# Row sums of the softmax brought into row layout by two transfers over memory instead of TensorE products

## The edit

The sums no longer go through TensorE. One transfer writes four rows of `sumT` (one of each head) to a small buffer in memory, a second reads them back with positions on the partitions: 128 partitions x 16 values of 4 bytes. `turn_sums` on SyncE issues both; it waits for VectorE's copy, and between the two transfers for the first to land. `attn_mix` waits for the second. `rsum` has two buffers, the bank count falls by one fill per group, the turning of st 0 stands in SyncE's group 6 ahead of `turn_sums`, that of st 1 to 3 in group 7 ahead of `turn_sums`, and the late store of the batch before stands behind the first stacking.

```diff
@@ -145,7 +149,7 @@
-        rsum = sb("a_rsum", [P, 4 * NS])
+        rsum = sb("a_rsum", [P, 2, 4 * NS])
...
@@ -270,6 +277,13 @@
             for st in range(NS):
                 turn(0, first_halves(st), st)
 
+            def turn_sums(n, copied):
+
+                sp.wait_ge(freed, copied)
+                sp.dma_start(head_sums[n % 2], sumT[0:P:DH, :]).then_inc(sums_out, 16)
+                sp.wait_ge(sums_out, 16 * (n + 1))
+                sp.dma_start(rsum[:, n % 2, :], head_sums[n % 2].rearrange("j (s p) -> p (j s)", p=P), allow_slow_non_contiguous=True).then_inc(sums_in[n % 2], 16)
+
             def half_of(rows, part):
 
                 return rows.rearrange("(t p) d -> p t d", p=P)[:, :, part * (D // 2):(part + 1) * (D // 2)]
...
@@ -292,7 +306,6 @@
                     load_rows(b + 1)
                 if has_prev:
                     load_residual(b, 0, has_prev)
-                    store(b - 1, 1)
 
                 for n in range(5):
                     if n == 3 and not has_prev:
...
@@ -313,21 +326,26 @@
                             dst, mid, last = qs[:, 8 * (n - 1) + j:8 * (n - 1) + j + 5:4, :], lo, hi
                         for at, half in ((0, hi), (DH, mid), (2 * DH, last)):
                             sp.dma_start(dst[at:at + DH], half).then_inc(stacked[n % 2], 16)
+                    if n == 0 and has_prev:
+                        store(b - 1, 1)
                     if n == 2:
                         load_residual(b, 1, has_prev)
                 for g in range(NG):
-                    if g == 7 and has_next:
-                        sp.wait_ge(pr_filled, (b + 1) * 12)
-                        turn(b + 1, halves_of[0], 0)
                     sp.wait_ge(freed, b * FILLS + AT["rows", g])
                     sp.dma_start(qs[3 * DH:3 * DH + 1, 4 * g:4 * g + 4, :], mrow[:, g % 2, :]).then_inc(ms_in[g % 2], 16)
                     if g == 7 and has_next:
                         for st in range(1, NS):
                             turn(b + 1, halves_of[st % 2], st)
+                    if g == 6 and has_next:
+                        sp.wait_ge(pr_filled, (b + 1) * 12)
+                        turn(b + 1, halves_of[0], 0)
+                    if g > 0:
+                        turn_sums(b * NG + g - 1, b * FILLS + AT["sums", g - 1])
                     if g == 6:
                         store(b, 0)
                     if not has_next and 2 <= g < 2 + TOE_AHEAD:
                         copy_toeplitz(sp, k_pad, toeplitz, toe_done, g - 2)
+                turn_sums(b * NG + NG - 1, b * FILLS + AT["sums", NG - 1])
 
             for b in range(nb):
                 batch(b, b > 0, b + 1 < nb)
...
@@ -446,14 +464,8 @@
                     nc.tensor.matmul(bank[0:16, 0:P], maxima[:, g % 2, :, :].rearrange("p j s -> p (j s)"), ident[:, :],
                                      start=True, stop=True).then_inc(filled, 1)
 
-                def out_transposes(n, copied, f, step=1):
-
-                    pe.wait_ge(freed, copied)
-                    bank = fill(f)
-                    for st in range(NS):
-
-                        m = nc.tensor.matmul(bank[:, 4 * st:4 * st + 4], sumT[:, st * P:(st + 1) * P], ident[:, 0:P:DH], start=True, stop=True)
-                    m.then_inc(filled, 1)
+                def out_transposes(n, f, step=1):
+
                     pe.wait_ge(oT_done, n + 1)
                     bank = fill(f)
                     for st in range(NS):
...
@@ -556,13 +568,12 @@
...
                             summed(g - 1)
-                            copied = f.now()
                         if t == 3 and g > 0:
-                            out_transposes(b * NG + g - 1, copied, f)
+                            out_transposes(b * NG + g - 1, f)
                 summed(NG - 1)
-                    out_transposes(b * NG + NG - 1, f.now(), f)
+                    out_transposes(b * NG + NG - 1, f)
...
@@ -735,20 +746,24 @@
                         dve.wait_ge(ms_in[g % 2], 16 * (b * 4))
                     nc.vector.tensor_scalar(mrow[:, g % 2, :], bank[0:16, 0:P], -1.0 / (QK_S * QK_S), None, ALU.mult).then_inc(freed, 1)
 
-                def attn_mix(g, n, f, step=1):
-
-                    bank = bank_ready(f)
-                    nc.vector.reciprocal(rsum[:, :], bank[:, 0:4 * NS]).then_inc(freed, 1)
-                    dve.wait_ge(freed, f.now())
+                def attn_mix(g, b_of, f, step=1):
+
+                    n = b_of * NG + g
+                    dve.wait_ge(sums_in[g % 2], 16 * (b_of * (NG // 2) + g // 2 + 1))
+                    part = rsum[:, g % 2, :]
+                    nc.vector.reciprocal(part, part).then_inc(rsum_step, 1)
+                    dve.wait_ge(rsum_step, n + 1)
                     bank = bank_ready(f)
                     wait(dve, x1_done, n)
                     if f is batch_fills and g == 0:
                         dve.wait_ge(sq_done, 8 * (b + 1))
-                    nc.vector.tensor_tensor(mixed.rearrange("p (h d) -> p h d", d=DH), bank[:, :].rearrange("p (h d) -> p h d", d=DH),
-                                            rsum[:, :].unsqueeze(2).to_broadcast([P, 4 * NS, DH]), ALU.mult).then_inc(freed, step)
-
-                def copy_sums():
+                    nc.vector.tensor_tensor(mixed.rearrange("p (s j d) -> p s j d", s=NS, d=DH),
+                                            bank[:, :].rearrange("p (s j d) -> p s j d", s=NS, d=DH),
+                                            part.rearrange("p (j s) -> p s j", s=NS).unsqueeze(3).to_broadcast([P, NS, 4, DH]), ALU.mult).then_inc(freed, step)
+
+                def copy_sums(n):
                     bank = bank_ready()
+                    wait(dve, sums_out, 16 * n)
                     nc.vector.tensor_copy(sumT[:, :], bank[:, :]).then_inc(freed, 1)
 
                 def side(job):
...
@@ -811,15 +826,15 @@
...
-                            copy_sums()
+                            copy_sums(b * NG + g - 1)
-                            attn_mix(g - 1, b * NG + g - 1, f)
+                            attn_mix(g - 1, b, f)
-                copy_sums()
+                copy_sums(b * NG + NG - 1)
-                    attn_mix(NG - 1, (b + 1) * NG - 1, f)
+                    attn_mix(NG - 1, b, f)
...
@@ -1652,6 +1667,7 @@
+    head_sums = nc.dram_tensor("head_sums", [2, 4, S], F32).ap()
```

More of the change, by code:

```diff
@@ L107, in fill_plan @@
             at["am3"] = n
-            n += (t == SUM_AT and g > 0) + 2 * (t == 3 and g > 0)
+            if t == SUM_AT and g > 0:
+                n += 1
+                at["sums", g - 1] = n
+            n += t == 3 and g > 0
             at["out", g - 1] = n
-    at["all"] = at["out", NG - 1] = n + 3
+    at["sums", NG - 1] = n + 1
+    at["all"] = at["out", NG - 1] = n + 2
     return at
@@ L121, with attention_phase @@
 CHUNKS = [4, 0, 1, 2, 3, 5]
-def attention_phase(nc, x, W_T, memory, memory_norm, memory_weight, k, ident, ident_in, k_pad, toeplitz, toe_done, x1, nb):
+def attention_phase(nc, x, W_T, memory, memory_norm, memory_weight, k, ident, ident_in, k_pad, toeplitz, toe_done, head_sums, x1, nb):
     with ExitStack() as ctx:
@@ L186, in attention_phase @@
         mem_in = sem("a_mem_in")
+        sums_out = sem("a_sums_out")
+        sums_in = [sem(f"a_sums_in{i}") for i in range(2)]
+        rsum_step = sem("a_rsum_step")
         k_in = sem("a_k_in")
@@ L213, in attention_phase @@
         SKIP = FILLS - AT["all"]
-        TAIL = 2 + SKIP
+        TAIL = 1 + SKIP
         HIS = 2 + 8
@@ L499, in batch @@
                     if stage == "k0" and has_prev:
-                        out_transposes(b * NG - 1, b * FILLS - TAIL, Count(b * FILLS - TAIL, -TAIL), 1 + SKIP)
+                        out_transposes(b * NG - 1, Count(b * FILLS - TAIL, -TAIL), 1 + SKIP)
                 def scores(g, t, pair):
@@ L653, in batch @@
                         if t == 3 and g > 0:
-                            f.n += 2
+                            f.n += 1
                             out_end = f.now()
@@ L801, in batch @@
                     if stage == "k0" and has_prev:
-                        attn_mix(NG - 1, b * NG - 1, Count(b * FILLS - TAIL, -TAIL), 1 + SKIP)
+                        attn_mix(NG - 1, b - 1, Count(b * FILLS - TAIL, -TAIL), 1 + SKIP)
                 for g in range(NG):
@@ L1664, in decoder_layer @@
         toe_done = [toe_done0, toe_done1, toe_done2, toe_done3]
-        attention_phase(nc, x, W_T, memory, memory_norm, memory_weight, k, ident, ident_in, k_pad, toeplitz, toe_done, x1, B)
+        attention_phase(nc, x, W_T, memory, memory_norm, memory_weight, k, ident, ident_in, k_pad, toeplitz, toe_done, head_sums, x1, B)
         with (
```

## The program it belongs to

```python
q, k, v = x @ Wq.T, x @ Wk.T, x @ Wv.T            # x is layer-normalised
scores = jnp.einsum('bsqhd,bthd->bqhst', qh, kh) * scale     # 4 x 8 heads of 32
probs  = jax.nn.softmax(scores, axis=-1)
a_dot  = jnp.einsum('bqhst,bthd->bsqhd', probs, vh)
a_mem  = sigma_q @ memory / (sigma_q @ memory_norm)
out    = a_dot * (1.0 - w) + a_mem * w
```

## Where the time went without the edit

| what | value |
|---|---|
| median of 3 runs | 6654.9 us (6651.34 to 6656.62) |
| the profiled execution's own time | 6652.04 us |
| its span in the trace | 6650.2 us |
| TensorE busy | 6487.5 us (98%) |
| VectorE busy | 5304.7 us (80%) |
| GpSimd busy | 3565.3 us (54%) |
| ScalarE busy | 2848.5 us (43%) |
| transfer queue q1, share of 16 engines | 27.5% |

### Profiler output for the unedited kernel

One profiled execution on the slowest core, in us unless ns is written; L12 is line 12 of the kernel. 1 busy time (PEld: TensorE's weight loads), 2 busy tenths in 40 slices (PEclk: granted clock), 3 DMA queues, 4 the chain that ended last, 5 costly groups with the idle time before them and its releaser, 6 DMA issues. The chain is left out here.

```text
span 6650.2 us, 99378 instructions
## 1 busy us (share of the span) xinstructions
PE 6487.5 (98%) x34052; PEld 2958.5 (44%) x34052; DVE 5304.7 (80%) x6956; ACT 2848.5 (43%) x3697; POOL 3565.3 (54%) x1883
## 2 busy tenths in 40 slices
PE   7999999999999999999799999999999999999899
PEld 3444444434444434444344444444444444444344
DVE  6667766667766667766699999999999999998787
ACT  3344433344433344434544444444444444444111
POOL 2455444455444455444567667666666766766000
PEclk9999999999999999999899999999999999999999
DMA  4222122221122221122222222222222222222677
GB/s 119 75 66 55 42 64 75 75 66 53 44 64 75 75 66 51 47 64 66 62 85 79 73 86 80 71 86 81 79 77 85 79 73 86 80 71 78 152 186 174
DMA packets 433689, 526.31 MB, mean 79 GB/s; under 512 B 232752, under 2 KB 333616, under 8 KB 433264
## 3 DMA queue, kind: packets, MB, share of 16 engines
q1 hardware_dynamic: 433264, 520.36, 27.5%
HBM read 305.30 MB, written 147.29 MB: 68 GB/s over the span
## 5 line engine op out<-in xcount | busy, mean ns | idle before, releaser
L389 POOL TENSOR_TENSOR a_base<-a_base,a_probs 128x1024 f32<-128x1024 f32 x512 | 1220.8, 2417 | 664.3 <-PE a_ps L523 600.9
L1047 POOL TENSOR_TENSOR c_z<-c_z 128x1024 f32<-128x1024 f32 (+1 forms) x512 | 1095.3, 2139 | 845.5 <-DVE c_z L1322 825.3
L715 DVE TENSOR_REDUCE a_max<-a_ps 128x1 f32<-128x512 f32 x2048 | 1329.0, 685 | 171.1 <-PE a_ps L429 167.9
L1110 PE MATMUL c_y<-c_u_hi,c_toe 128*128 128x512 f16 x3584 | 1359.7, 379 | 7.0 <-DVE c_z L1322 4.7
L1111 PE MATMUL c_y<-c_u_lo,c_toe 128*128 128x512 f16 x3584 | 1359.5, 379 | 0.0
L1112 PE MATMUL c_y<-c_u_hi,c_toe 128*128 128x512 f16 x3584 | 1359.2, 379 | 0.0
L634 ACT ACTIVATE a_probs<-a_score 128x1024 f32<-128x1024 f32 x768 | 773.0, 1024 | 458.1 <-PE a_score L511 427.5
L1322 DVE TENSOR_TENSOR c_z<-c_y,c_cT 128x512 f32<-128x512 f32 x1024 | 678.7, 681 | 178.3 <-PE c_y L1112 174.0
L1201 ACT ACTIVATE c_u_hi<-c_u 128x1024 f16<-128x1024 f32 x512 | 539.9, 1055 | 600.6 <-DVE c_u L1296 591.2
L1314 DVE TENSOR_TENSOR c_u_lo<-c_u,c_u_hi 128x1024 f16<-128x1024 f32 x512 | 760.3, 1494 | 3.0 <-ACT c_u_hi L1201 3.0
L429 PE MATMUL a_ps<-a_ks,a_qs 96*128 96x512 f16 x2048 | 747.2, 382 | 2.7 <-issue 0.6
(11 more groups left out here) (152 smaller groups left out, 9579.2 us busy)
## 6 DMA issues: line engine op xcount, KB each, us to landing
c_toe<-toeplitz_halves SPq DMA_DIRECT2D x64, 704.0 KB, 5.5
a_xin<-in_x SPq DMA_DIRECT2D x64, 512.0 KB, 5.3
a_xres<-in_x SPq DMA_DIRECT2D x32, 1024.0 KB, 5.8
a_qs<-a_qk_hi SPq DMA_DIRECT2D x512, 64.0 KB, 2.0
x_rows<-a_xres SPq DMA_DIRECT2D x32, 1024.0 KB, 4.4
c_xr<-x_rows SPq DMA_DIRECT2D x64, 512.0 KB, 7.1
c_cT<-in_ctx_T SPq DMA_DIRECT2D x64, 512.0 KB, 3.7
c_cr<-in_ctx SPq DMA_DIRECT2D x64, 512.0 KB, 5.2
```

The lines of the kernel that those rows point to most:

```text
L389: nc.gpsimd.tensor_tensor(base[:, g % 2, heads, :], base[:, g % 2, heads, :], block_of(g, t)[:, heads, :], ALU.add).then_inc(added, 1)
L715: nc.vector.reduce_max(maxima[:, g % 2, chunk, c:c + 1], bank[:, :], AX_X).then_inc(freed, 1)
L1047: nc.gpsimd.tensor_tensor(zz[:, :, 0:width], zz[:, :, 0:width], zz[:, :, width:2 * width], ALU.add).then_inc(tree_step, 1)
L1110: nc.tensor.matmul(out[:, :], w_hi, hi[:, cols], start=first, stop=False, skip_group_check=True)
```

## Measured

About level: a run takes 0.32% more time than it did.

The kernel after takes 6675.05 us (median; 6670.78 to 6677.75) against 6652.65 us before in the same comparison, a ratio of 1.0032 with a 95% interval of 1.0022 to 1.0042: 22 us slower. The profiled execution took 6675.41 us, its span is 6673.6 us.

What follows compares the result with a forecast made beforehand. The prediction took TensorE to bound the attention, outside group 6: 6655 us less 103 for the products removed, plus 80 given back in group 6, gave 6632 us, with a range of 6555 to 6725 us.

Steps and rivals of the forecast that it cites:

- The gain: In ordinary groups, taking eight small f32 products off TensorE saves 0.92 us each; about seven of eight groups pay, 103 us.
- The added latency: From the copy's end to the reciprocal 8.2 us remain; write and read of the sums take 6 to 9 us.
- The rival of a late read in every group: Ordinary groups: read over 9 us, mix some 1.5 us late, 103 us lost, about 6750 us; slower overall 0.36.
- Group 6 pays: In group 6, st 1's turning and ScalarE's exponentials come 4 to 7 us later, 15 batches; 60 to 105 us, say 80.
- The sum: Whole kernel: 6655 us, less 103 for the products, plus 80 for group 6, gives 6632 us.

## Review

### Why the prediction was wrong

The prediction gave 6632 us and a gain as the likelier outcome; 6675 us were measured, a loss. The main cause is a place that it did not look at: in the last batch the three Toeplitz copies for the convolution, which SyncE issues between a group's transfers, now leave only after the sums' transfers, and so 3.8 us ahead of the row of maxima (a 4 KB transfer that TensorE's next scores need) instead of 14.5 us. TensorE waits 11.2 to 11.3 us for that row in each of three groups. With these copies alone moved out of the last batch's groups, the changed kernel took 6632.7 us instead of 6675.05: 42 us, nearly twice the whole loss. A wait for VectorE's copy of the sums put in front of the copies in the kernel before, with nothing else changed, cost 30 us.

- **The gain: the eight small products that turned a group's sums on TensorE are saved in seven of eight groups, 7 x 16 x 0.92 = 103 us.** Right in kind, too large. With the products out and no transfers in their place the kernel took 6565.2 us, 88 us less than before. An ordinary group became 0.84 us shorter, not 0.92: the 0.92 us lie between weight loads, and the first of these starts 0.22 us ahead of its matmul. The matmuls on either side of the products and transposes start 1.50 us apart before and 0.66 us apart after: 0.84 us. Group 6 gave back only 0.09 us, as the prediction had it, but the stretch from group 7 to the end of the batch gave only 0.30. With the transfers in place an ordinary group is 0.75 us shorter.
- **The added latency: the write lands in 1.7 us, the read in at most 7.5, and ordinary groups are mostly on time.** Right, and easily: the read was issued 1.8 us after the write and landed in 2.8 us, and in an ordinary group (read issued at 2152.14, division at 2159.28 us) the sums are there some 4 us before they are needed. In 2 of 128 divisions VectorE waited for them, 8.9 us together. The rival of a late read in every group did not come about. But the sum put the transfers' own cost at nothing: with copies and store both out of the way the kernel took 6582.7 us, 17 us more than without the transfers (19 us when each is taken against the kernel before of its own comparison).
- **Group 6 pays 60 to 105 us, say 80, since SyncE's wait, the read and a 1 MB store now stand ahead of the transposing transfer of the next batch's second block (st 1), which lands 4 to 7 us later.** The mechanism was right, the size too large: ScalarE waited 76.2 us for that transfer in 15 batches where it had waited 34.9, so 2.8 us longer each time, and TensorE stood 3.5 us on average for the row of maxima, which the prediction did not name. Of the three things in front, the store was nearly all: with it alone put back ahead of the first turning the kernel took 6626.8 us, so its place cost 48 us.
- **The sum, 6655 - 103 + 80 = 6632 us.** This is the step that failed, by a missing term. The measured terms are 88 off, 17 to 19 on for the transfers, 48 to 50 on for the store and 42 to 44 on for the Toeplitz copies: 19 to 25 on, where 22 were measured. The diff showed the copies' two lines as unchanged context below `turn_sums`; that a wait had been put in front of them was to be read there. The estimate covered the steady batch and left out the last one, which alone issues something else. That the kernel with only the copies moved took 6632.7 us, the forecast itself, is luck: 15 us too much for the products and 17 to 19 us left out for the transfers cancel 30 to 32 us too much for group 6.

What the Toeplitz copy does to a transfer behind it was tested from two sides. On ScalarE's queue instead of SyncE's, one group earlier, the copies cost less (6650.3 us instead of 6675.05), but one group still waited, 6.2 us for the sums and 6.6 us for the row, which landed 12.5 and 12.2 us after their issue. So the order of one queue isn't all of it; small transfers on another queue can also stand behind the copies. The Trainium skill, "DMA: Bandwidth & Descriptors", section "Issuing engines are not separate DMA queues", says that transfers started by different engines end up on the same 16 engines and interleave there; this trace agrees in that SyncE's two small transfers were held up by a copy that ScalarE had started. Which of the engines the copies hold was not measured. While one runs, the share of the 16 engines is 0.11 to 0.14 at 41 to 49 GB/s (windows below), about what two of sixteen would show, and slices of the same page reach 185 GB/s, so it isn't a want of bandwidth over all engines. Why SyncE is held 7.55 us in issuing the row behind a copy, where 0.56 us was measured before, stays open.

### What to carry to other kernels

A wait put into a queue's program delays everything below it, and each transfer below must be asked what comes behind it and by when that is needed: a long transfer is harmless 14 us ahead of a small urgent one and costs 11 us when it stands 4 us ahead. Read the first and the last iteration apart from the steady one; here fourteen batches each became 1.0 us faster, the first one 1.3 us slower, and the last one lost 39 us in three stretches. Taking work from the engine that is the limit does pay, but the places in the queue decide whether it is seen: the same change is worth 69 us with the copies and one store moved.

### What the runs showed of the hardware

- A read of 2,048 pieces of 4 bytes from memory into 128 partitions landed in 2.8 us (2.7 at least, 4.5 at most, over 128 of them), little more than the 1.7 us of a row of 4 KB before. The mean of 45 ns for a packet on an engine, by which the prediction bounded it, was far too high for tiny ones: between 2000 and 2200 us the queue has 16,576 packets more than before and its share rises from 22.7% to 26.7%, an estimate of 8 ns for each.
- A memory-to-memory copy, 384 and 320 KB at 41 to 49 GB/s, kept the 4 KB row behind it for 14.2 to 14.4 us from issue to landing (three rows of the last batch), at a transfer share of 0.11 to 0.14.
- TensorE's wait has an aftermath. Windows of the last batch of the kernel after; columns are the window, its length, the busy time (and instructions) of TensorE, its weight loads, VectorE, ScalarE and GpSimd, the granted clock, the transfer share, and GB/s:

```profile
3150.00:3155.00 5.00, 3.53 (x21) 1.25 (x19) 4.57 (x9) 2.86 (x3) 5.00 (x3) 1.00 0.13 45
3155.00:3160.00 5.00, 0.00 (x0) 0.00 (x0) 0.11 (x1) 0.00 (x0) 1.74 (x2) 0.73 0.14 49
3160.00:3165.00 5.00, 0.12 (x1) 0.14 (x2) 0.00 (x0) 0.00 (x0) 0.00 (x0) 0.50 0.11 41
3165.00:3170.00 5.00, 5.00 (x19) 0.86 (x21) 1.39 (x2) 1.41 (x2) 0.00 (x0) 0.50 0.00 0
3170.00:3175.00 5.00, 5.00 (x34) 1.39 (x34) 2.85 (x6) 2.15 (x3) 0.27 (x1) 0.90 0.02 5
```

TensorE stands from 3153.6 to 3164.9 us, and the granted clock falls from 1.00 to 0.50, that is from 2.4 to 1.2 GHz. When the row has come, TensorE is busy throughout the next 5 us at 0.50 (19 instructions), and in the 5 us behind them it has 0.90 (34 instructions). The stretch lost 14.3 us (28.50 against 14.18 us with the copies moved), of which 11.3 are the wait itself. The 3 us beyond it fit the clock: an estimate from the two windows is 5 x 0.50 + 5 x 0.10 = 3.0 us. The Trainium skill, "TensorE: Matmul & The Clock Gate", section "What's actually happening", names 1.2 GHz for the idle engine; the trace agrees, with 0.50 of 2.4 GHz.
